# One single-precision product in place of three split ones in the experts' second layer

## The diff under test

The second layer takes the hidden values and the weights in fp32 and makes one product of each of the three row groups. The low parts of both, the steps that made them, and the copy of the weights by ScalarE are gone. The weights are loaded straight into the two buffers that the product reads, by the same queue, once the second-layer product of two blocks before is done. What was waited for at the low parts is now waited for at the copy of the hidden values and at the loads.

```diff
-            (wuh, wul, wdh, wdl), end = place(A, [
+            (wuh, wul, wd), end = place(A, [
...
-                ("wdh", [P, 2, FT, C], F32R), ("wdl", [P, 2, FT, C], F32R)])
+                ("wd", [P, 2, FT, C], F32)])
...
-                ("bh", [P, 2, FT, P], F32R),
+                ("bh", [P, 2, FT, P], F32),
...
                 def down_weights(i, n):
                     e = expert_at(i)
+                    if type(n) is not int:
+                        sp.wait_ge(s["down_done"], i + 2)
                     for j in range(ND):
-                        if n is not None:
-                            sp.wait_ge(s["pool_lo"], NG * n + NU + j + 1)
-                        sp.dma_start(rawd[0:rows(j), j], w2[ds(e), j * P:j * P + rows(j)].rearrange("a p n -> p (a n)")).then_inc(s[f"wd_in{j}"], 16)
+                        sp.dma_start(buffer(wd, n, j)[0:rows(j)], w2[ds(e), j * P:j * P + rows(j)].rearrange("a p n -> p (a n)")).then_inc(s[f"wd_in{j}"], 16)
...
-                    if here:
-                        when_more(sp, i, turn, down_weights)
+                    if type(i) is not int or i >= 2:
+                        when_more(sp, i - 2, turn_after, down_weights)
                     if ahead:
                         when_more(sp, i + 1, turn, up_weights)
...
-                    for j in range(ND):
-                        r = rows(j)
-                        pool.wait_ge(s["wd_hi"], ND * n + j + 1)
-                        pool.tensor_tensor(buffer(wdl, n, j)[0:r], rawd[0:r, j], f32(buffer(wdh, n, j)[0:r]), ALU.subtract).then_inc(s["pool_lo"], 1)
...
-                    if not is_first(i):
-                        follows, n = held[at - 1]
-                        with act.If(follows > 0):
-                            split_down(n)
...
-                def b_lo(i, p):
-                    dve.wait_ge(s["b_hi"], i + 1)
-                    dve.tensor_tensor(bl[:, p], ps_h[:, 0:FT], f32(bh[:, p]), ALU.subtract).then_inc(s["b_lo"], 1)
...
                 def down(i, p, n):
-                    pe.wait_ge(s["b_lo"], i + 1)
-                    pe.wait_ge(s["pool_lo"], NG * n + NG)
+                    pe.wait_ge(s["b_hi"], i + 1)
                     if not is_first(i):
                         pe.wait_ge(s["y_evicted"], i)
                     for f in range(FT):
                         r = rows(f)
-                        hi, lo = (buffer(v, n, f)[0:r] for v in (wdh, wdl))
-                        for k, (l_, r_) in enumerate(((bh, hi), (bh, lo), (bl, hi))):
-                            last = pe.matmul(ps_o[:], l_[0:r, p, f], r_, start=(f == 0 and k == 0),
-                                             stop=(f == FT - 1 and k == 2))
+                        pe.wait_ge(s[f"wd_in{f}"], 16 * (n + 1))
+                        last = pe.matmul(ps_o[:], bh[0:r, p, f], buffer(wd, n, f)[0:r], start=f == 0, stop=f == FT - 1)
                     last.then_inc(s["down_done"], 1)
```

More of the change, by code:

```diff
@@ L858, in build @@
             PER = 3
-            (wuh, wul, wdh, wdl), end = place(A, [
+            (wuh, wul, wd), end = place(A, [
                 ("wuh", [P, 2, CK, 2 * F], F32R), ("wul", [P, 2, CK, 2 * F], F32R),
-                ("wdh", [P, 2, FT, C], F32R), ("wdl", [P, 2, FT, C], F32R)])
+                ("wd", [P, 2, FT, C], F32)])
             assert end <= Bx
-            (rawu, rawd, rows_in, hid, ah, al, bh, ev, uv, fw, bw, piece0), end = place(Ch, [
-                ("rawu", [P, CK, 2 * F], F32), ("rawd", [P, FT, C], F32), ("rows_in", [P, NROWS, C], F32),
+            (rawu, rows_in, hid, ah, al, bh, ev, uv, fw, bw, piece0), end = place(Ch, [
+                ("rawu", [P, CK, 2 * F], F32), ("rows_in", [P, NROWS, C], F32),
                 ("hid", [P, FT * P], F32),
                 ("ah", [P, 2, CK, P], F32R), ("al", [P, 2, CK, P], F32R),
-                ("bh", [P, 2, FT, P], F32R),
+                ("bh", [P, 2, FT, P], F32),
                 ("ev1", [P, 2, T], F32),
@@ L874, in build @@
             piece = (piece0, piece1)
-            (bl, gatev), end2 = place(top[0], [("bl", [P, 2, FT, P], F32R), ("gatev", [P, F], F32)])
+            (gatev,), end2 = place(top[0], [("gatev", [P, F], F32)])
             assert end2 <= nc.sbuf_usable_end
@@ L916, in lo_count @@
             def lo_count(n, j):
-                return s["pool_lo"], NG * n + j + 1
+                return s["pool_lo"], NU * n + j + 1
             def buffer(t, n, j):
@@ L970, in body @@
                     ahead = not (type(i) is int and i >= NBLK - 2)
-                    here = not (type(i) is int and i >= NBLK - 1)
                     if not (type(i) is int and i >= NBLK - NROWS):
@@ L986, in _ @@
                 up_weights(NBLK, None)
-                down_weights(NBLK, None)
+                down_weights(NBLK, 0)
                 for p in range(2):
@@ L992, in _ @@
                 every_block(sp, body)
+                when_more(sp, NBLK - 2, turn_after, down_weights)
                 for i in range(NBLK - 3, NBLK):
@@ L1044, in split_up @@
                         act.activation(buffer(wuh, n, j), rawu[:, j], ACT.Copy).then_inc(s["wu_hi"], 1)
[L1046 to L1050, removed]
                 def looked_up(i):
@@ L1059, in body @@
                         held[at] = looked_up(i)
-                    if not is_first(i) and at - 1 not in held:
-                        held[at - 1] = looked_up(i - 1)
                     if not is_last(i):
@@ L1095, in _ @@
                 split_up(0)
-                split_down(0)
                 exps(0)
@@ L1194, in body @@
                     hidden(i, p)
-                    if not is_first(i):
-                        b_lo(i - 1, 1 - p)
                     late(u, pu, part)
@@ L1206, in _ @@
                 every_block(dve, body)
-                b_lo(NBLK - 1, (NBLK - 1) % 2)
                 early(NUNIT - 1, (NUNIT - 1) % 2, PER - 1)
@@ L1224, in turn_h @@
                     if not is_first(i):
-                        pe.wait_ge(s["b_lo"], i)
+                        pe.wait_ge(s["b_hi"], i)
                     for f in range(FT):
```

## The computation

```python
def _swiglu(t, wa, wb, wo):
    h = jax.nn.silu(t @ wa.T) * (t @ wb.T)
    return h @ wo.T
...
scores = jax.nn.softmax(t @ gate_w.T, axis=-1)
weights, indices = jax.lax.top_k(scores, TOP_K)
y = jnp.zeros_like(t)
for e in range(N_EXPERTS):
    w_e = jnp.sum(jnp.where(indices == e, weights, 0.0), axis=-1)
    y = y + _swiglu(t, w1[e], w3[e], w2[e]) * w_e[:, None]
z = _swiglu(t, sw1, sw3, sw2)
return (y + z).reshape(shape)
```

## Baseline

| what | us |
|---|---|
| median of three runs | 1106.67 |
| the profiled execution's own time | 1107.81 |
| its span in the trace | 1106.1 |
| TensorE busy in the span | 800.3 |
| VectorE busy | 918.0 |
| ScalarE busy | 524.1 |
| GpSimd busy | 454.2 |

### Profiler output for the unedited kernel

The page is one execution under the profiler, slowest core; times in us unless marked ns, Lnnn a source line. Parts: engine busy times, 40 slices in busy tenths (PEclk is TensorE's granted clock), DMA queues, the critical chain, the costliest instruction groups (busy, mean ns, idle before and its releaser), DMA issues. The chain is left out here.

```text
span 1106.1 us, 15681 instructions
## 1 busy us (share of the span) xinstructions
PE 800.3 (72%) x3948; PEld 608.8 (55%) x3949; DVE 918.0 (83%) x979; ACT 524.1 (47%) x858; POOL 454.2 (41%) x352
## 2 busy tenths in 40 slices
PE   1036878898998469968877877989814777768764
PEld 1025656676775369867766866878712333333332
DVE  7998989999720399988979978999926999999885
ACT  3335632323121443444434443563314888888884
POOL 4763234414357560455065164461054544452210
PEclk9998889898998789979978988999966789998898
DMA  3327742310135844455554554662175334431111
GB/s 120 107 74 276 257 144 94 134 67 20 39 129 204 277 139 151 158 194 168 164 172 134 177 164 144 216 207 100 40 231 149 86 98 95 113 87 39 38 39 39
DMA packets 66243, 146.02 MB, mean 132 GB/s; under 512 B 7731, under 2 KB 7731, under 8 KB 65907
## 3 DMA queue, kind: packets, MB, share of 16 engines
q1 hardware_dynamic: 54422, 112.68, 31.1%
q0 software_dynamic: 9728, 25.17, 9.0%
q10 hardware_dynamic: 2016, 7.34, 2.1%
HBM read 103.75 MB, written 41.42 MB: 131 GB/s over the span
## 5 line engine op out<-in xcount | busy, mean ns | idle before, releaser
L1003 POOL TENSOR_TENSOR wul<-rawu,wuh 128x704 f32 (+1 forms) x64 | 113.9, 1811 | 169.9 <-ACT wuh L1044 169.9
L1237 PE MATMUL ps<-wuh,ah 128*128 x376 | 136.5, 363 | 42.2 <-POOL wul L1003 38.5
L1237 PE MATMUL ps<-wul,ah 128*128 x376 | 129.7, 345 | 0.0
L1237 PE MATMUL ps<-wuh,al 128*128 x376 | 129.4, 344 | 0.0
L777 PE MATMUL ps_u<-xh,s13h 128*128 128x512 f32 (+1 forms) x192 | 83.8, 437 | 38.9 <-DVE hf L613 20.3
L1237 PEld LDWEIGHTS ps<-wuh,ah 128*128 128x128 f32 x376 | 78.1, 208 | 50.5 <-issue 50.4
L1567 PE MATMUL ps_i<-wq,xqT 128*128 128x512 bf16 x256 | 75.6, 462 | 33.5 <-DVE pre L1514 32.4
L1069 ACT ACTIVATE gatev<-ps 128x352 f32<-128x352 f32 x47 | 21.8, 463 | 158.8 <-DVE piece L1164 80.7
L1007 POOL TENSOR_TENSOR wdl<-rawd,wdh 128x512 f32 (+3 forms) x48 | 66.1, 1405 | 44.7 <-ACT wdh L1050 44.7
L777 PE MATMUL ps_u<-xl,s13h 128*128 128x512 f32 (+1 forms) x192 | 80.7, 420 | 0.0
L777 PE MATMUL ps_u<-xh,s13l 128*128 128x512 f32 (+1 forms) x192 | 80.1, 417 | 0.0
(11 more groups left out here) (229 smaller groups left out, 2358.9 us busy)
## 6 DMA issues: line engine op xcount, KB each, us to landing
rawu<-w SPq DMA_DIRECT2D x64, 352.0 KB, 3.5
rows_in<-xslots SPq DMA_DIRECT2D x47, 256.0 KB, 3.0
yslots<-y_sb SPq DMA_DIRECT2D x47, 256.0 KB, 2.8
xslots<-zero SPq DMA_DIRECT2D x9, 1280.0 KB, 6.3
k_in<-kT SPq DMA_DIRECT2D x32, 256.0 KB, 3.2
rawd<-w SPq DMA_DIRECT2D x32, 256.0 KB, 3.7
piece<-wp SPq DMA_DIRECT2D x16, 512.0 KB, 4.5
raw<-wp ACTq DMA_DIRECT2D x14, 512.0 KB, 4.2
```

Source lines behind the costliest of these rows:

```text
L1003: pool.tensor_tensor(buffer(wul, n, j), rawu[:, j], f32(buffer(wuh, n, j)), ALU.subtract).then_inc(s["pool_lo"], 1)
L1237: last = pe.matmul(ps[:, p, 0:F], l_[:, p, c], r_, start=(c == 0 and k == 0), stop=(c == CK - 1 and k == 2))
```

## Forecast, written ahead of the run

VectorE was taken to set the pace within experts and GpSimd's weight split at consecutive changes, with TensorE the bound afterwards. Queue -15, undisturbed blocks -2 and loads +3 gave about -14 us: 1093 us, range 1074 to 1110.

## Timing with the edit

Change in run time: -2.7%.

The changed kernel took 1076.25 us (median of 4 runs, 1074.77 to 1080.52) against 1106.88 us before: ratio 0.9734, 95% interval 0.9701 to 0.9767, so 30.6 us less. The profiled execution has a span of 1075.8 us, against 1106.1 us.

A forecast was written before the change was run, and what follows sets the result against it.

The forecast's parts named there:

- hardly counts: Expert stage: less GpSimd traffic may speed VectorE a little, which hardly matters once TensorE is the bound; no gain was counted.
- queue time ahead of the next expert's split: At seven of fifteen expert changes, the next first-layer split starts some 3.5 us sooner: 25 us at most, 15 counted.
- the step on undisturbed blocks: 32 blocks without expert change: VectorE falls from 7.76 to 7.2 us, TensorE rises from 7.2 to 7.7 and bounds: -2 us.
- VectorE's and ScalarE's own work: Each block loses one VectorE subtraction of 0.55 us; blocks without a change end even to 0.15 us better, -2 us.
- The price of the single-precision product: Second layer on TensorE: 0.87 us a product, three 2.6 us against 2.1 for nine reduced ones, +0.5 us a block.
- The loads: New direct weight loads wait for the product two blocks back, with about a block's time to land: small waits, +3 us.
- The side on which the time ends slower: Single-precision products at say 1.2 us each add 1.5 us of TensorE work in 47 blocks: near 1130 us; chance of slower 0.16.

## Review

### Why the prediction was wrong

The prediction said 1093 us (1074 to 1110), 13.7 us faster; measured were 1076.25 us, 30.6 us faster. The direction was right and the time inside the range, but the gain was more than twice the forecast.

**The main cause.** GpSimd's three subtractions of second-layer weights per expert. With them alone taken from the kernel before, it took 1080.35 in place of 1105.95 us, 25.6 us less; with nearly equal work put back alone, for nobody's use, the changed kernel took 1101.88 in place of 1076.25 us, 25.6 us more. They acted in two ways: they held single VectorE instructions up for 4 to 9 us, and they stood in GpSimd's queue ahead of the next expert's split.

**The step that failed: that a VectorE freed of GpSimd's traffic "hardly counts".** This gave a gain near nothing for what proved the larger part. The prediction let GpSimd's work cost only queue time ahead of the next expert's split, 15 us of at most 25. With only the queue time put back (fills of 2.8 us per expert at the old place) the changed kernel lost 9.8 us, so the queue was mis-sized too, at 15. With the subtractions put back there, it lost 25.6 us, and the long stalls of VectorE were back. With the subtractions put directly behind the same expert's first-layer split it lost 7.8 us; there one long stall was left, and it alone made one block 10.4 us longer. VectorE's instructions in the expert stage took 69.7 us over their undisturbed time before and 37.6 us after. At each of the seven changes where the second-layer split stood directly ahead of the next expert's first-layer split, one VectorE instruction took 4.2 to 9.3 us in place of 0.4 to 1.3. The cost was uneven: with the subtractions gone, the block intervals with the two longest stalls were 10.1 and 8.0 us shorter, those with the other five 0.4 to 4.4. Behind the longest TensorE stood idle for 7.23 us, and then ran its next products at a granted clock of 0.50. The rows to see it were in the trace before: an instruction of median 1.27 us that once took 9.26 us.

**TensorE's clock was left out.** The prediction priced idle time at its length alone. With GpSimd's subtractions taken out and TensorE's instructions the same, its granted clock in the expert stage was 0.94 in place of 0.90, and its busy time 5.9 us shorter, beside 25.0 us less idle time (one profiled execution each).

**TensorE's bound: the step on undisturbed blocks was wrong too, in the other direction.** The prediction divided an 80 us stretch by its blocks, 8.06 us each, took VectorE for the bound there, and let the extra 0.5 us of products vanish in its slack. A stretch without a change shows TensorE busy 16.00 of 16.00 us already before, and 6.70 us a block. These blocks went to 7.16 us, the full difference of the product (2.3 to 2.7 us a block). The product alone in the kernel before cost 11.0 us (95% interval 7 to 14). The prediction had 2 us gained in these blocks, VectorE's subtraction gone as well. Near expert changes the product cost nothing (288.0 to 286.2 us).

**VectorE's and ScalarE's own work.** The prediction let VectorE's shorter work give way at once to TensorE's bound, for 2 us, and gave ScalarE's copies no gain. Put back alone, the copies and the subtraction cost 6.7 us.

**What held.** The price of the single-precision product, 0.87 us from transposes 0.11 us apart and from instruction counts, came out as 6 instructions in 2.6 us. (One transpose alone takes 0.27 us in the trace, not the 0.29 stated; the 0.11 fits the former.) Queue time was a real part of the gain, though not the larger. The loads: 3 us of small waits foreseen, 3.9 us measured on TensorE. The side on which the time ends slower needed products of 1.2 us; they took 0.87.

**The account.** -25.6 (GpSimd) + 11.0 (product) - 6.7 (VectorE, ScalarE) = -21.3 us of -30.6. The other 9 us are not attributed; the 95% intervals of the three runs are some 7, 3 and 7 us either way, so they may be noise. On the 46 intervals between blocks, one profiled execution each, the sum is -30.9 + 6.6 - 7.9 = -32.2 us, against -31.4 measured. The parts were measured on different sides of the change and overlap at the same blocks. The direct loads, which no run undid, may have a share; that is not shown.

### What to carry to other kernels

Find the bound from a stretch without an event and, apart from it, from the stretches around events; an average of both names the wrong engine for each. When work leaves GpSimd, look at the longest executions of VectorE's SBUF-only instructions beside their median: that loss showed here as busy time of VectorE, not as a wait, and two of the seven long stalls carried most of its cost. Extra work on TensorE cost its full time where it was saturated and nothing where it waited for others, so price it block by block; and price an idle stretch together with the clock behind it.

### What the runs showed of the hardware

A VectorE instruction that met four first-layer subtractions of GpSimd standing directly behind second-layer ones was let in only after many of them: 9.26 us, through six, for an instruction of 1.27 us; 10.09 us, through seven, for one of 0.68 us. Where the four began after an idle GpSimd, or behind fills of 0.9 us each, the engines took turns: VectorE's longest was 2.8 us, and the four took up to 8.6 us in place of 6.6. They took turns, too, where three subtractions stood directly behind the four, with their inputs ready. So it is not enough that subtractions follow each other without a gap, and what decides is not shown by any run here.

After 7.23 us of idle time TensorE ran its second-layer products 0.43 us apart, at a granted clock of 0.50; in undisturbed blocks they came 0.23 us apart at 1.00.

The same contention is still in the changed kernel: 37.6 us of excess on VectorE.
